# Sharing the last pass of two sparse layers with VectorE, batched top-2 routing, and a gate branch moved inside the state space loop

**Profile.** The page is one execution under the profiler, slowest core; times in us unless marked ns, Lnnn a source line. Parts: engine busy times, 40 slices in busy tenths (PEclk is TensorE's granted clock), DMA queues, the critical chain, the costliest instruction groups (busy, mean ns, idle before and its releaser), DMA issues. The chain is left out here.

```text
span 2002.4 us, 39913 instructions
## 1 busy us (share of the span) xinstructions
PE 1708.6 (85%) x14208; PEld 1262.5 (63%) x14208; DVE 1081.9 (54%) x3473; ACT 908.2 (45%) x1886; POOL 850.2 (42%) x1265
## 2 busy tenths in 40 slices
PE   7999999999969799999997019994678984897898
PEld 4777777777757577777776007883455652565676
DVE  5667676667637566666663102335684333245676
ACT  4667676667625344444442003333651333443343
POOL 2444444444416444444442673446565454023222
PEclk9999999999979899999997559996777995999899
DMA  8000000000030000000001121213301211000000
GB/s 294 1 1 2 1 1 2 1 1 1 1 133 0 1 2 2 2 2 2 2 2 2 44 68 50 59 42 100 117 2 24 75 53 42 0 1 1 6 17 22
DMA packets 56890, 59.22 MB, mean 30 GB/s; under 512 B 20801, under 2 KB 50786, under 8 KB 55666
## 3 DMA queue, kind: packets, MB, share of 16 engines
q1 hardware_dynamic: 49042, 40.45, 6.7%
q0 software_dynamic: 6656, 13.74, 2.1%
q10 hardware_dynamic: 1008, 2.56, 0.3%
HBM read 40.90 MB, written 23.28 MB: 32 GB/s over the span
## 5 line engine op out<-in xcount | busy, mean ns | idle before, releaser
L1754 DVE CUSTOM_DVE_ANT_0 att_E<-att_S,later_keys 128x128 f32<-128x128 f32 (+1 forms) x512 | 152.5, 355 | 150.2 <-PE att_S L1655 150.2
L1826 ACT ACTIVATE att_E<-att_E,att_mx 128x128 f32<-128x128 f32 (+1 forms) x512 | 190.9, 443 | 54.1 <-DVE att_mx L1754 54.1
L1867 POOL TENSOR_TENSOR att_E<-att_E,att_rec 128x256 f32<-128x256 f32 x128 | 78.4, 612 | 314.3 <-DVE att_rec L1782 314.3
L1434 DVE TENSOR_TENSOR ffn_H<-ffn_up_ps,ffn_G 128x704 f32<-128x704 f32 (+1 forms) x72 | 56.9, 792 | 248.1 <-ACT ffn_G L1323 240.4
L1501 POOL DMA_INDIRECT back<-ffn_YS,ffn_XG x112 | 107.2, 957 | 144.6 <-DVE ffn_YS L1449 127.0
L1819 ACT ACTIVATE att_PT<-att_T 128x768 f32<-128x768 f32 x128 | 103.8, 811 | 69.4 <-PE att_T L1641 67.5
L1254 PE MATMUL ffn_up_ps<-w_f_up,ffn_XGT 128*128 x368 | 131.9, 498 | 3.9 <-DVE ffn_H L1434 2.7
L1868 POOL TENSOR_TENSOR att_E<-att_E,att_rec 128x512 f32<-128x512 f32 x128 | 133.0, 1039 | 0.0
L1323 ACT ACTIVATE ffn_G<-ffn_up_ps 128x704 f32<-128x704 f32 (+1 forms) x72 | 48.8, 677 | 176.7 <-PE ffn_up_ps L1254 176.7
L2087 DVE TENSOR_TENSOR att_QK<-att_pj,w_a_qk_bias 128x512 f32<-128x512 f32 x128 | 88.6, 692 | 73.1 <-PE att_pj L2030 69.1
L2163 POOL TENSOR_TENSOR att_E<-att_E,att_mx 128x512 f32<-128x512 f32 x64 | 66.8, 1043 | 136.7 <-DVE att_mx L2072 136.7
(11 more groups left out here) (347 smaller groups left out, 4223.8 us busy)
## 6 DMA issues: line engine op xcount, KB each, us to landing
ffn_XG<-rows SPq DMA_DIRECT2D x112, 65.0 KB, 1.9
ffn_XS<-back SPq DMA_DIRECT2D x24, 256.0 KB, 5.0
rows<-in_f_pad SPq DMA_DIRECT2D x1, 4680.0 KB, 27.9
w_f_up<-in_f_up SPq DMA_DIRECT2D x1, 2816.0 KB, 12.0
rows<-in_f_pad SPq DMA_DIRECT2D x1, 2600.0 KB, 35.1
w_f_up<-in_f_up SPq DMA_DIRECT2D x1, 2304.0 KB, 8.2
x_tok<-in_x_tok SPq DMA_DIRECT2D x1, 2048.0 KB, 14.4
out_x<-ffn_XN SPq DMA_DIRECT2D x8, 256.0 KB, 2.1
```

The lines of the kernel that those rows point to most:

```text
L1754: nc.vector.tensor_tensor_reduce(E[:, g % NE, h, cols], S[:, h, cols], hidden, 1.0, 3e38, ALU.add, ALU.min, mx[:, g % 2, h, q:q + 1]).then ...
L1826: ex = nc.scalar.activation(e, e, ACT.Exp, bias=mx[:, g % 2, h, q:q + 1], scale=-1.0)
```

**Timings so far.**

| what | us |
|---|---|
| time, median of 3 runs | 2005.28 |
| profiled execution, own time | 2004.2 |
| its span | 2002.4 |
| TensorE (PE) busy | 1708.6 (85%) |
| VectorE (DVE) busy | 1081.9 (54%) |
| ScalarE (ACT) busy | 908.2 (45%) |
| GpSimd (POOL) busy | 850.2 (42%) |
| layer 0: logits in SBUF, DVE's first look for maxima | 587.90 |
| layer 0: first product of the tile loop on DVE | 598.71 |
| sparse layer with K = 2: first GpSimd step of the last pass, start of the last store's copies | 1379.15, 1408.07 |
| sparse layer with K = 1: the same | 1655.72, 1682.68 |
| state space: silu(z) loop, first matmul | 1689.67 |
| state space: first matmul of the convolution | 1707.80 |
| state space: last copy to xT | 1851.15 |

**Reference program.**

```python
def _L0_ffn_ref(x, gate_w, Wu, Wv, Wo):
    logits = jnp.einsum('bnd,de->bne', x, gate_w)
    topv, topi = jax.lax.top_k(logits, K)                  # K = 2, E = 8
    w = jax.nn.softmax(topv, axis=-1)
    u = jnp.einsum('bnd,edr->bner', x, Wu)
    v = jnp.einsum('bnd,edr->bner', x, Wv)
    s = jax.nn.silu(u) * v
    Y = jnp.einsum('bner,erd->bned', s, Wo)
    y_sel = jnp.take_along_axis(Y, topi[..., None], axis=2)
    out = jnp.einsum('bnkd,bnk->bnd', y_sel, w)
    return out
...
def _layernorm(x, axis=-1, eps=1e-05):
    m = jnp.mean(x, axis=axis, keepdims=True)
    v = jnp.var(x, axis=axis, keepdims=True)
    return (x - m) / jnp.sqrt(v + eps)
```

```python
def _L3_attn_ref(x, in_proj_w, conv_w, conv_b, x_proj_w, dt_proj_w, dt_proj_b, A_log, D, C_proj_w, out_proj_w):
    ...
    xz = x @ in_proj_w.T
    x_in, z = jnp.split(xz, 2, axis=-1)
    ...
    xc = xc + conv_b[None, :, None]
    xc = jnp.transpose(xc, (0, 2, 1))
    ssm = xc @ x_proj_w.T
    dt_r, Bm, _Cm = jnp.split(ssm, [DT_RANK, DT_RANK + D_STATE], axis=-1)
    delta = jax.nn.softplus(dt_r @ dt_proj_w.T + dt_proj_b)
    delta = jnp.clip(delta, 0.001, 0.1)
    ...
    A_bar = jnp.exp(delta * A)
    ...
    B_bar = (A_bar - 1.0) / A_safe * Bm

    def step(h, ab_bb):
        ab, bb = ab_bb
        h = ab * h + bb
        return (h, h)
    ...
    y = jnp.einsum('lbn,dn->bld', hs, C_proj_w)
    y = y + xc * D
    out = y * jax.nn.silu(z) @ out_proj_w.T
    return out
```

**Patch.** Three parts. (1) Feed-forward layer 0's routing finds the two largest logits by reductions, comparisons and a minimum over an index, each one operation over all 32 tiles, in place of a maximum and an index operation for each tile; ScalarE loads the first tile's x before it waits for the routing. (2) In the last pass of both sparse layers the two small operations on mean and variance (`VE`, `NM`) move from GpSimd to VectorE, and so does the normalization of the fourth tile of each group, one group later; GpSimd keeps the power, `BI` and the third tile. (3) In the state space layer silu(z) is computed inside the loop over pairs, two matmuls of 512 columns on TensorE behind the output product, into banks `dl` and `bm`, and two activations on ScalarE; the first loop is gone.

```diff
--- before.py
+++ after.py
@@ -108,6 +108,8 @@
...
@@ -152,6 +154,29 @@
 
         dve.wait_ge(self.logits_done, 1)
         link(nc.vector.tensor_copy(lg[:, :, :].rearrange("p t e -> p (t e)"), lg_ps))
+        if top == "pair":
+            low, first = self.low, self.first
+            iota = k["iota"][:, 0:E].rearrange("p (t e) -> p t e", t=1).to_broadcast([P, NT, E])
+            for r, hot in enumerate((comb, eq)):
+                link(nc.vector.tensor_reduce(top8[:, :, r:r + 1], lg[:, :, :], AX.X, ALU.max))
+                if r == 1:
+                    nc.vector.tensor_tensor(rt[:, :, 0:1], top8[:, :, 1:2], top8[:, :, 0:1], ALU.subtract).then_inc(self.route, 1)
+                link(nc.vector.tensor_tensor(low[:, :, :], lg[:, :, :], top8[:, :, r:r + 1].to_broadcast([P, NT, E]), ALU.is_lt))
+                link(nc.vector.scalar_tensor_tensor(out=low[:, :, :], in0=low[:, :, :], scalar=float(E), in1=iota, op0=ALU.mult, op1=ALU.add))
+                link(nc.vector.tensor_reduce(first[:, :, :], low[:, :, :], AX.X, ALU.min))
+                link(nc.vector.tensor_tensor(hot[:, :, :], iota, first[:, :, :].to_broadcast([P, NT, E]), ALU.is_equal))
+                if r == 0:
+                    link(nc.vector.scalar_tensor_tensor(out=lg[:, :, :], in0=comb[:, :, :], scalar=-1e30, in1=lg[:, :, :], op0=ALU.mult,
+                                                        op1=ALU.add))
+            dve.wait_ge(self.exp_done, 1)
+
+            link(nc.vector.tensor_scalar(rt[:, :, 2:3], rt[:, :, 1:2], 1.0, None, ALU.add))
+            link(nc.vector.reciprocal(wgt[:, :, 0:1], rt[:, :, 2:3]))
+            link(nc.vector.tensor_tensor(wgt[:, :, 1:2], rt[:, :, 1:2], wgt[:, :, 0:1], ALU.mult))
+            link(nc.vector.tensor_tensor(comb[:, :, :], comb[:, :, :], wgt[:, :, 0:1].to_broadcast([P, NT, E]), ALU.mult))
+            link(nc.vector.tensor_tensor(eq[:, :, :], eq[:, :, :], wgt[:, :, 1:2].to_broadcast([P, NT, E]), ALU.mult))
+            nc.vector.tensor_tensor(comb[:, :, :], comb[:, :, :], eq[:, :, :], ALU.add).then_inc(self.comb_ready, 1)
+            return
         for t in range(NT):
             mx = nc.vector.max(top8[:, t, :], lg[:, t, :])
         link(mx)
@@ -159,14 +184,7 @@
             mx = nc.vector.max_index(idx8[:, t, :], top8[:, t, :], lg[:, t, :])
         link(mx)
         link(nc.vector.tensor_copy(idx[:, :, :], idx8[:, :, 0:2]))
-        if top == "pair":
-            nc.vector.tensor_tensor(rt[:, :, 0:1], top8[:, :, 1:2], top8[:, :, 0:1], ALU.subtract).then_inc(self.route, 1)
-            dve.wait_ge(self.exp_done, 1)
-
-            link(nc.vector.tensor_scalar(rt[:, :, 2:3], rt[:, :, 1:2], 1.0, None, ALU.add))
-            link(nc.vector.reciprocal(wgt[:, :, 0:1], rt[:, :, 2:3]))
-            link(nc.vector.tensor_tensor(wgt[:, :, 1:2], rt[:, :, 1:2], wgt[:, :, 0:1], ALU.mult))
-        elif top == "full":
+        if top == "full":
             nc.vector.tensor_tensor(ex[:, :, :], lg[:, :, :], top8[:, :, 0:1].to_broadcast([P, NT, E]), ALU.subtract)\
               .then_inc(self.route, 1)
             dve.wait_ge(self.exp_done, 1)
@@ -184,11 +202,7 @@
         link(nc.vector.tensor_tensor(comb[:, :, :], iota, idx[:, :, 0:1].to_broadcast([P, NT, E]), ALU.is_equal))
         if top != "one":
             link(nc.vector.tensor_tensor(eq[:, :, :], iota, idx[:, :, 1:2].to_broadcast([P, NT, E]), ALU.is_equal))
-        if top == "pair":
-            link(nc.vector.tensor_tensor(comb[:, :, :], comb[:, :, :], wgt[:, :, 0:1].to_broadcast([P, NT, E]), ALU.mult))
-            link(nc.vector.tensor_tensor(eq[:, :, :], eq[:, :, :], wgt[:, :, 1:2].to_broadcast([P, NT, E]), ALU.mult))
-            link(nc.vector.tensor_tensor(comb[:, :, :], comb[:, :, :], eq[:, :, :], ALU.add))
-        elif top == "full":
+        if top == "full":
             link(nc.vector.tensor_tensor(comb[:, :, :], comb[:, :, :], eq[:, :, :], ALU.add))
             link(nc.vector.tensor_tensor(comb[:, :, :], comb[:, :, :], ex[:, :, :], ALU.mult))
             if E > 8:
@@ -322,8 +336,6 @@
 
         @block.scalar
         def _(act_eng):
-            routing.scalar(act_eng)
-
             def load_x(t, o):
 
                 if there(t, o):
@@ -332,6 +344,9 @@
                     alone(act_eng)
                     src = xT_in[:, (t + o) * P:(t + o + 1) * P] if isinstance(t, int) else xT_in[:, bass.ds((t + o) * P, P)]
                     nc.scalar.activation(x_cur[:, o % 2, :], src, ACT.Copy).then_inc(x_loaded, 1)
+
+            load_x(0, 0)
+            routing.scalar(act_eng)
 
             def step(t, r):
                 if there(t, r // U):
@@ -346,7 +361,7 @@
                         alone(act_eng)
                         scale = routing.wgt[:, one(t + r // U), 0]
                     nc.scalar.activation(G[:, b, 0:d["F"]], up_ps[:, b, 0:d["F"]], act, scale=scale).then_inc(g_ready, 1)
-                if r % U == U - 1:
+                if r >= 0 and r % U == U - 1:
                     load_x(t, r // U + 1)
                 r1 = r - 1
                 if there(t, r1 // U):
@@ -1140,8 +1155,8 @@
         YS = m.sb("YS", [P, SENT, C])
         BS = m.sb("BS", [P, T4, 6])
         MV = m.sb("MV", [P, 2, T4, 2])
-        VE = m.sb("VE", [P, T4, 1])
-        NM = m.sb("NM", [P, T4, 1])
+        VE = m.sb("VE", [P, 2, T4, 1])
+        NM = m.sb("NM", [P, 2, T4, 1])
         RS = m.sb("RS", [P, 2, T4, 1])
         BI = m.sb("BI", [P, 2, T4, 1])
         up_ps = m.ps("up_ps", [P, 4, 512])
...
@@ -1285,6 +1302,7 @@
             for g in range(NG):
                 pe.wait_ge(act_xn, g + 1)
                 pe.wait_ge(xn_ready, g + 1)
+                pe.wait_ge(dve_xn, g + 1)
                 if due(count := g - 1):
                     pe.wait_ge(xT_stored, count)
                 for u in range(T4):
@@ -1450,23 +1468,34 @@
                         y.then_inc(y_ready, 1)
             if bias is not None:
                 dve.wait_ge(acc_done, 8)
-            for g in range(NG):
-                dve.wait_ge(back[g], 16 * K)
-                x4 = x_tok[:, T4 * g:T4 * g + T4, :]
-                for r in range(K):
-                    nc.vector.tensor_tensor(x4, x4, result_rows(g, r), ALU.add).then_inc(sum_done, 1)
-                    dve.wait_ge(sum_done, K * g + r + 1)
-                if due(count := g):
-                    dve.wait_ge(stats_ready, count)
-                for u in range(T4):
-                    bn = nc.vector.bn_stats(BS[:, u, :], x_tok[:, T4 * g + u, :])
-                bn.then_inc(bn_done, 1)
-                dve.wait_ge(bn_done, g + 1)
-                if due(count := g - 1):
-                    dve.wait_ge(scale_ready, count)
-                for u in range(T4):
-                    st = nc.vector.bn_aggr(MV[:, g % 2, u, :], BS[:, u, :])
-                st.then_inc(stats_ready, 1)
+            for g in range(NG + 1):
+                if g < NG:
+                    q = g % 2
+                    dve.wait_ge(back[g], 16 * K)
+                    x4 = x_tok[:, T4 * g:T4 * g + T4, :]
+                    for r in range(K):
+                        nc.vector.tensor_tensor(x4, x4, result_rows(g, r), ALU.add).then_inc(sum_done, 1)
+                        dve.wait_ge(sum_done, K * g + r + 1)
+                    for u in range(T4):
+                        bn = nc.vector.bn_stats(BS[:, u, :], x_tok[:, T4 * g + u, :])
+                    bn.then_inc(bn_done, 1)
+                    dve.wait_ge(bn_done, g + 1)
+                    if due(count := g - 1):
+                        dve.wait_ge(scale_ready, count)
+                        dve.wait_ge(xn_ready, count)
+                    for u in range(T4):
+                        st = nc.vector.bn_aggr(MV[:, q, u, :], BS[:, u, :])
+                    st.then_inc(stats_ready, 1)
+                    dve.wait_ge(stats_ready, g + 1)
+                    nc.vector.tensor_scalar(VE[:, q, :, :], MV[:, q, :, 1:2], EPS, None, ALU.add)
+                    nc.vector.tensor_scalar(NM[:, q, :, :], MV[:, q, :, 0:1], -1.0, None, ALU.mult).then_inc(ve_ready, 1)
+                if g == 0:
+                    continue
+                p = (g - 1) % 2
+                dve.wait_ge(ve_ready, g)
+                dve.wait_ge(scale_ready, g)
+                x1 = x_tok[:, T4 * (g - 1) + 3, :]
+                nc.vector.tensor_scalar(x1, x1, NM[:, p, 3, :], RS[:, p, 3, :], ALU.add, ALU.mult).then_inc(dve_xn, 1)
 
         @block.gpsimd
         def _(pool):
@@ -1502,20 +1531,16 @@
                   .then_inc(sent[b % SENT], 16)
             for g in range(NG):
                 q = g % 2
-                pool.wait_ge(stats_ready, g + 1)
+                pool.wait_ge(ve_ready, g + 1)
                 if due(count := g - 1):
                     pool.wait_ge(act_xn, count)
-                nc.gpsimd.tensor_scalar(VE[:, :, :], MV[:, q, :, 1:2], EPS, 1.0, ALU.add, ALU.mult).then_inc(pool_ln, 1)
```

(51 more changed lines are left out.)

**Predicted.** Four stretches in series, bound by VectorE (routing), GpSimd (last pass, K = 1) and TensorE (state space): gains of 3.2, 4.8, 2 and 7 us, about 17 us together, gave 1988 us, between 1983 and 1996.

**Outcome.** New time over old: 0.9852, so faster.

The kernel now takes 1976.44 us (median of 4 runs, 1974.73 to 1982.26) against 2006.36 us for the kernel before on the same chips (4 runs, 2004.71 to 2011.38): ratio 0.9852, interval 0.9824 to 0.9879. The profiled executions took 2004.2 and 1977.5 us by their own time; their spans are 26.7 us apart, and that is the difference that the traces can explain.

The account below looks back on a forecast made before the run.

Parts of the forecast that it names:

- 7 us for this layer: State space layer: first loop of 18.1 us removed, gate's matmuls added to the pairs' loop, gain 7 us.
- the first pair: State space loop: the gate's matmuls make the first pair 1.7 us longer.
- the gate of the second and third pair: State space loop, the two pairs between the first and the full ones: gate adds "little" time.
- Full passes: State space loop: gate costs 1.8 us against 0.63 us of TensorE's waiting, 1.2 us longer in each of five pairs.
- The low clock at the layer's start: State space: about 3 us of the 18.1 us first loop is low granted clock, which the convolution now pays.
- Table loads: State space: ScalarE's added table loads should fall into its idle time before the exponential.
- The case in which everything stood in series: State space: gate's matmuls, activations, two table loads in series with the recurrence, 5.5 us per pair, about 2024 us; slower 0.02.
- Last pass, K = 1: Sparse layer: VectorE replaces GpSimd as slower side, period 3.37 to 2.6 us, seven periods give some 4.8 us.
- Last pass, K = 2: Sparse layer: VectorE has one more sum, period 3.3 us against a mean of 3.6, gain 2 us.
- Routing: Layer 0: VectorE alone sets the tile loop's start, 10.8 us becomes about 7.6 us, gain 3.2 us.
- The early load of x: Layer 0: only readies work that VectorE then starts later anyway; no gain counted.

Follow-up runs that it names:

- last passes alone: The kernel before with only the shared last pass of the two sparse layers changed: 1993.87 us, ratio 0.9946 (0.9928 to 0.9964).

**Why the prediction was right in its direction and wrong in its size.**

The main cause of the measured outcome: the change takes 28 to 30 us off, of which the state space layer gives 14.0 by the traces and 13.2 by the time of the kernel with that part alone (1991.00 against 2004.15 us); the last passes of the two sparse layers give 9.2 and the routing of layer 0 about 4 us. In the state space layer an 18 us loop of TensorE is replaced by work inside the pipeline, and that work costs only 4 us net, because in two passes it fills waits of TensorE that had cost it its full clock. The prediction had 7 us for this layer and 17 us for the whole. It was wrong in this step, and short in the size of three others.

The layer in four stretches, in us, from its first matmul over the output products of the state (y products, one in each pass) to the next layer's first matmul. The forecast column splits its sum: 18.1 us of loop less 3 for the low clock and 1.7 for the first pair in the first stretch, and five full pairs at 1.2, one of them in the second stretch and four in the third:

| stretch | before | after | forecast | measured |
|---|---|---|---|---|
| layer's start to first y product | 39.59 | 25.83 | -13.4 | -13.8 |
| first to third y product | 33.83 | 30.94 | +1.2 | -2.9 |
| third to seventh | 60.91 | 64.20 | +4.8 | +3.3 |
| seventh to the next layer | 29.78 | 29.14 | 0 | -0.6 |

- **The step that failed: the gate of the second and third pair was priced as "little".** The forecast took these two pairs' matmuls to be hidden in TensorE's waits, at no cost and no gain. They saved 1.7 us each. It had read the full pass of 15.23 us and not the two ahead of it, which took 16.92 and 16.91 us although they hold less work. TensorE waited 2.94 us for the scan ahead of each of them, the granted clock of the stretch was 0.90, and the convolution behind the wait took 4.76 and 4.90 us in place of 3.60. With the gate in the wait these passes take 15.22 and 15.72 us at clock 1.00. With two matmuls that nothing reads put into each of these waits of the kernel before, and nothing else, the passes took 15.23 us both, 3.4 us less, and the layer 3.9 us less (ratio of the kernel 0.9983, 0.9972 to 0.9993). With the gate narrowed to 8 columns there in the kernel after, they took 16.91 and 17.41 us, 3.4 us more, and the layer 3.8 us more. In the stretch from the first to the third y product the forecast was off by 4.1 of the 6.6 us by which it misjudged the layer: 3.4 are the clock, 0.7 the price of the one full pair in it, which cost 0.5 us and not 1.2. The Trainium skill says of the clock, on the page "TensorE: Matmul & The Clock Gate", section "Part 1: The HAM clock gate (the "warmup" mystery)", that "the default state is throttled, and activity releases the throttle". This case's traces agree as far as they go: behind the waits the clock was low and came back while TensorE worked, and with matmuls added in the waits it stayed at full.
- **Full passes: right in the mechanism, too large.** A pass went from 15.23 to 16.05 us, 0.8 in place of 1.2. The gate's two matmuls take 1.72 us, close to the estimated 1.8. But the forecast took 0.63 us as all that TensorE had free, the idle time in the row; in the kernel before there was 1.23 us from the start of the last transposes (1775.97) to the y product (1777.20), of which the transposes themselves need 0.44, as they do after (1748.36 to 1748.80). So 0.79 us was free. The y product, which now has its input early, is 0.1 us shorter too (1.72 to the next matmul against 1.82).
- **The low clock at the layer's start** moved to the convolution as forecast: its first two runs take 9.59 us at a granted clock of 0.73, where two at full clock take 7.2. Together with the first pass's gate and the rest of that stretch it costs 4.2 us beside the 18.0 us of the loop, forecast 4.7.
- **Table loads: right for one, and harmless for the other.** The forecast had both added loads of ScalarE's function tables in its idle time before the exponential. Rows of ScalarE in a full pass of the kernel after, from the timeline, the two added loads and the exponential:

```profile
1755.01 1.28 ACT L2627 ACT_TABLE_LOAD   x1
1756.65 0.63 ACT L2627 ACTIVATE ssm_ex<-ssm_pre 128x512 f32<-128x512 f32 x1 [0.36 <-DVE ssm_pre L2708]
...
1762.58 1.28 ACT L2649 ACT_TABLE_LOAD   x1
```

  The load of 1.28 us for the exponential stands ahead of the wait for VectorE's `pre` and is over 0.36 us before the exponential starts. The other added load, for silu, stands behind the pass's convolution, where the scan no longer waits for ScalarE. The chain of the recurrence is not longer by either. The case in which everything stood in series, 2024 us, did not come.
- **Last pass, K = 1: mechanism right, 4.8 forecast, 5.8 measured** from VectorE's first sum to the last store (29.85 us before, 24.01 after). GpSimd set the period before, VectorE does after, as forecast. The forecast's own sum doesn't come out: seven periods at 3.37 less 2.6 are 5.4, not 4.8. In the traces seven periods took 22.40 us before, as the last two were 2.84 and 2.85 us, and 17.03 after, 5.4 less; the last 0.5 us come from the first group, whose normalization starts 4.05 us after VectorE's first sum in place of 4.52. The forecast counted five steps of GpSimd in a group; the trace has six operations, and three of them left.
- **Last pass, K = 2: 2 forecast, 3.1 measured** (32.80 to 29.70 us). The period became 3.17 us and not 3.3: 2.6 us over the seven, and 0.5 again from the first group. In both passes the new work of VectorE was counted too dear, at 0.7 us a group: from VE to the next sum it is 0.41 us with K = 2 and 0.47 with K = 1. VE and NM start 0.08 us apart with K = 2 and 0.15 with K = 1.
- **Routing: 3.2 forecast, 3.5 measured** between the two marks on VectorE, 7.28 us in place of the estimated 7.6. The layer as a whole gained 4.2 us by the means of four traces with and four without. The 0.7 us between may be the clock, which came back to full earlier in the traces with the new routing (granted clock 25 to 30 us into the layer 0.88 to 1.00 against 0.50 to 0.63); no run tests this.
- **The early load of x: right**, it was said to be worth nothing, and with it alone taken back the kernel took 1975.13 us against 1976.44, layer 0 96.43 against 96.51.

The errors all had one sign. Each term took the new work at a rounded-up price, and the largest took it as work alone, where it also kept an engine busy that pays for waiting.

**What to carry to other kernels.**

Before pricing work that moves into a pipeline, read every pass of it and not only the steady one: here the passes that held less work and took longer were waits followed by slow matmuls, and work put into the wait was cheaper than free. When such a wait can't be shortened, two matmuls into an unused bank at that point show within one run what the clock is worth there; here that gained 0.17% (0.07 to 0.28%) by itself. When work moves from the engine that sets a period to one that sits idle in it, price the new period from the rows of the engine that takes it over, and small operations by the distance of their starts (0.08 us with K = 2), not by their length (0.17 us).

**What the runs showed of the hardware that was not expected.**

- Waits of TensorE of 2.94 and 2.60 us had matmuls at the lower clock behind them, one of 1.22 us at the same place had not. What lies between was not tried.
- VectorE slows GpSimd, and hardly the other way round. GpSimd's two normalizations took 1.40 us while VectorE ran the sum of two SBUF operands and 0.88 us when it did not (last pass with K = 1, before); after the change the power takes 1.49 us in the groups in which that sum runs beside it and 1.01 us in the last, where it doesn't. VectorE's sum takes 0.66 to 0.69 us throughout. One group of the pass with K = 2 goes the other way: where the power starts 0.01 us ahead of the sum it takes 1.01 us, and the two sums behind it 1.46 in place of 1.41. The page "GPSIMD Engine Reference" of the Trainium skill, section "1. Specifications", says that GpSimd's SBUF interfaces are shared with VectorE and that they contend when a VectorE instruction has two SBUF inputs. The trace agrees: the statistics of VectorE, with one input, ran beside a normalization of 0.88 us.
- The last feed-forward layer, which the change doesn't touch, took 149.6 to 149.7 us in six of the eight traces and 153.2 and 153.4 us in two (last passes alone, early load taken back). In these two the granted clock between 10 and 20 us into the layer was 0.60 and 0.59, in the six others 1.00. So 3.6 us of a single run can be the clock at the start of one layer, and single times of such kernels should be compared layer by layer.
